# The score and softmax front of one chunk moved between two halves of the next chunk's projection stage

## What was changed

`emit_A2a` is cut in two after the matmuls that broadcast the decay (L555); its rest, with the three silus (L563 to L565), the making of `stb` and the transposes of K with their copy, becomes `emit_A2tail`. `chainB` is cut in two after the exp of the softmax (L740); its rest, the reciprocal and the making of `qtb`, becomes `chainB2`. For head 0 of chunk c-1 the first half of `chainB` is now emitted before `emit_A2tail(c)` and `chainB2` after it. For head 1 and for the last chunk of a pass the two halves follow one another as before. No instruction is added, removed or resized.

```diff
@@ emit_A2a
                     S.inc(i, "pe")
                 mk_dc = S.val("pe")
+
+                M[c]["dc"] = mk_dc
+
+            def emit_A2tail(c):
+                pp = c % 2
+                sl2 = pp * 512
+                gi = hpg * nch + c
+                mk_proj = mk_proj_hist[gi]
+                mk_dd = M[c]["dd"]
+                mk_dc = M[c]["dc"]
 
                 @block.scalar
                 def _(sc, mk_proj=mk_proj, sl2=sl2):
...
@@ chainB
                     i = sc.activation(out=eok[:], in_=okf[:], func=AF.Exp,
                                       bias=smcol[:, 0:1], accum_out=smcol[:, 1:2])
                     S.inc(i, "sc")
-                mk_eok = S.val("sc")
-
-                @block.vector
-                def _(v, hs=hs, mk_eok=mk_eok):
+                M[c][f"eok{h}"] = S.val("sc")
+
+            def chainB2(c, h):
+                sl2 = (c % 2) * 512
+                hs = sl2 + h * 256
+
+                @block.vector
+                def _(v, hs=hs, mk_eok=M[c][f"eok{h}"]):
                     S.wait(v, "sc", mk_eok)
                     i = v.reciprocal(out=smcol[:, 2:3], in_=smcol[:, 1:2])
...
@@ the loop over the chunks
                 emit_A2a(c)
                 if c >= 1:
                     chainB(c - 1, 0)
+                emit_A2tail(c)
+                if c >= 1:
+                    chainB2(c - 1, 0)
...
                     chainA(c - 1, 1, M[c - 1]["qtTv0"])
                     chainB(c - 1, 1)
+                    chainB2(c - 1, 1)
```

More of the change, by code:

```diff
@@ L888, in build_nc @@
                 chainB(cl, 0)
+                chainB2(cl, 0)
                 chainC(cl, 0, stc)
@@ L893, in build_nc @@
                 chainB(cl, 1)
+                chainB2(cl, 1)
                 chainC(cl, 1, stc)
```

## The computation

```python
xn = layernorm(x)
q, k, v = silu(xn @ Wq.T), silu(xn @ Wk.T), silu(xn @ Wv.T)
f = log_sigmoid(xn @ Wf.T) / 8.0;  s = 1.0 - exp(f)
# per head, over time t
S1 = S1 * exp(f_t)[None, :] + k_t[:, None] * s_t[None, :];  ok_t = q_t @ S1
qv_t = softmax(ok_t)
S2 = S2 * exp(f_t)[:, None] + s_t[:, None] * v_t[None, :];  ov_t = qv_t @ S2
o = silu(ov);  attn = (rmsnorm(o) * g_w) @ Wo.T
out = x + attn + ffn(xn)      # ffn: int8 activations, ternary weights
```

## Baseline

| | |
|---|---|
| median of 3 runs | 5661.5 us (5661.09 to 5663.82) |
| the profiled execution: its own time | 5668.32 us |
| span of its slowest core | 5666.5 us (cores: 5643.9 to 5666.5 us) |
| PE busy | 2245.9 us (40%) |
| DVE busy | 2156.6 us (38%) |
| ACT busy | 1436.4 us (25%) |
| POOL busy | 292.8 us (5%) |
| chain that ended last, by engine | PE 26%, DMA 25%, DVE 24%, ACT 15%, issue 9% |

### One profiled run, no edit

One profiled execution on the slowest core, in us unless ns is written; L12 is line 12 of the kernel. 1 busy time (PEld: TensorE's weight loads), 2 busy tenths in 40 slices (PEclk: granted clock), 3 DMA queues, 4 the chain that ended last, 5 costly groups with the idle time before them and its releaser, 6 DMA issues.

```text
span 5666.5 us, 37041 instructions; the slowest of 8 cores (5643.9 to 5666.5 us)
## 1 busy us (share of the span) xinstructions
PE 2245.9 (40%) x10534; PEld 1017.1 (18%) x10534; DVE 2156.6 (38%) x4980; ACT 1436.4 (25%) x2000; POOL 292.8 (5%) x487
## 2 busy tenths in 40 slices
PE   0000344444444244444444436433644265515563
PEld 0000222222222122222222212101211021102211
DVE  4444444444444444444444433222332223132412
ACT  0000344444444244444444413001300021002200
POOL 0001000000000000000000000110011000100010
PEclk9999766666666566666666667556865586557756
DMA  7766200000000300000000032221223222312131
GB/s 242 276 222 193 47 20 19 21 18 22 17 23 10 78 23 17 23 17 23 17 23 17 4 100 78 74 78 60 75 69 92 55 74 63 104 45 78 56 99 50
DMA packets 201142, 371.51 MB, mean 66 GB/s; under 512 B 127216, under 2 KB 135408, under 8 KB 193776
## 3 DMA queue, kind: packets, MB, share of 16 engines
q0 software_dynamic: 67056, 230.72, 13.4%
q1 hardware_dynamic: 133888, 138.43, 8.8%
HBM read 314.58 MB, written 41.94 MB: 63 GB/s over the span
## 4 chain that ended last, share of the span: by engine, by line
PE 26%; DMA 25%; DVE 24%; ACT 15%; issue 9%; DVEq 1%; SPq 0%; ACTq 0%; POOLq 0%; POOL 0%
DMA wdslab<-wdq_s 6%; PE pd L1335 4%; PE pd L1141 4%; DMA wslab<-wuq_s 4%; DMA wslab<-wgq_s 3%; PE pd L1147 3%; PE ps_f L490 3%; ACT L740 3%; DVE tmpu L634 2%; PE pd L1488 2%; DVE s1b L651 2%; DVE s1f L648 2%; DMA wtmp<-wdT 2%; DVE tmpu L639 2%; ACT L563 1%
## 5 line engine op out<-in xcount | busy, mean ns | idle before, releaser
L1335 PE MATMUL pd<-wdslab,gcvt 128*128 128x512 bf16 x1024 | 444.2, 587 | 361.4 <-DMA wdslab<-wdq_s 232.1
L490 PE MATMUL ps_f<-wf_b,xnT 128*128 128x512 bf16 x512 | 226.1, 621 | 746.0 <-DVE s2b L661 514.9
L1141 PE MATMUL pd<-xqTg,wslab 128*128 128x512 bf16 x1024 | 294.5, 440 | 434.1 <-DMA wslab<-wuq_s 355.6
L441 ACT ACT_TABLE_LOAD x64 | 82.1, 1283 | 1154.2 <-DVE lncol L434 1154.2
L1159 ACT ACT_TABLE_LOAD x128 | 164.2, 1283 | 658.1 <-PE pd L1147 658.1
L827 ACT ACT_TABLE_LOAD x128 | 164.2, 1283 | 625.2 <-DVE eok L819 625.2
L1177 DVE TENSOR_TENSOR guT<-pd,sgT 128x512 f32<-128x512 f32 x128 | 88.5, 692 | 594.3 <-ACT sgT L1159 594.3
L1323 DVE CAST gcvt<-guqT 128x256 bf16<-128x256 int8 x256 | 74.4, 293 | 584.8 <-PE pd L1335 584.8
L762 PE MATMUL ps_m<-identb,qtb 128*128 128x128 bf16 x256 | 47.6, 289 | 534.4 <-DVE qtb L750 534.4
L1147 PE MATMUL pd<-xqTg,wslab 128*128 128x512 bf16 x1024 | 259.3, 399 | 0.0
L1028 ACT ACT_TABLE_LOAD x16 | 20.5, 1283 | 856.9 <-DVE lncol L1021 856.9
(11 more groups left out here) (188 smaller groups left out, 4994.2 us busy)
## 6 DMA issues: line engine op xcount, KB each, us to landing
wdslab<-wdq_s POOLq DMA_DIRECT2D x256, 256.0 KB, 2.9
wtmp<-wgT SPq DMA_DIRECT2D x16, 2048.0 KB, 11.2
wtmp<-wuT SPq DMA_DIRECT2D x16, 2048.0 KB, 10.8
wtmp<-wdT SPq DMA_DIRECT2D x64, 512.0 KB, 4.5
xin<-x POOLq DMA_DIRECT2D x64, 512.0 KB, 4.9
wslab<-wgq_s POOLq DMA_DIRECT2D x32, 1024.0 KB, 6.1
wslab<-wuq_s POOLq DMA_DIRECT2D x32, 1024.0 KB, 6.3
wgq_s<-wqb POOLq DMA_DIRECT2D x8, 1024.0 KB, 15.1
```

The source lines that it names most:

```text
L490: i = t.matmul(out=dst_ps[:], lhsT=xnTs(dc), rhs=wsb[:, dc * 512:(dc + 1) * 512], start=(dc == 0), stop=(dc == 7))
L1141: i = t.matmul(out=pdg[:, 0:512], lhsT=wslab[:, gbase + dc * 512 + isl * 128: gbase + dc * 512 + (isl + 1) * 128], rhs=xqTg[:, dc * GTOK:( ...
L1335: i = t.matmul(out=pd[sg * 2 + bi2][:, half * 512:(half + 1) * 512], lhsT=gcvt[:, ppd * 256 + bi2 * 128: ppd * 256 + (bi2 + 1) * 128], rhs ...
```

## On the chip

Change in run time: +1.8%.

| | before | changed |
|---|---|---|
| median | 5662.06 us (8 runs, 5658.76 to 5673.95) | 5763.02 us (8 runs, 5755.49 to 5778.78) |
| ratio to before | 1 | 1.0179, 95% interval 1.0166 to 1.0193 |
| span of the profiled execution | 5666.5 us | 5757.7 us |
| ACT busy, instructions | 1436.4 us, 2000 | 1436.8 us, 2000 |

The change costs 101 us, 1.63 us in each of the 62 chunks (31 in each of two passes) that it touches. ACT does the same work in the same busy time; what grew is waiting. The changed file is longer, so the lines have moved: the silus are at L573 to L575 (before L563 to L565), the transposes at L601 (L591), okf at L729 (L719), the exp at L750 (L740), the reciprocal at L762 (L748) and the matmul with `qtb` at L776 (L762).

The account below looks back on a forecast made before the run. The prediction took the mixer loop as bound by a serial chain across ACT, PE and DVE, no engine busy half the time. 62 chunks at 1.55 us more add 96 us to 5661.5: 5758 us, 8 in 10 between 5736 and 5777.

Parts of the forecast that it names:

- The chain: Mixer loop, serial waits between ACT, PE and DVE per chunk: reciprocal and qtb end 1.5 us later, 1.55 us with the clock.
- the first VectorE step of the softmax (okf): Softmax front, no longer waiting for the silus: okf can start near 1524.3, 1.03 us after the decay matmul starts.
- ScalarE was free for the silus: ACT in program order: idles 2.8 us, runs the exp block, is free for the silus at about 1527.25.
- the transposes at the lower clock: K transposes on PE: after some 6 us idle they may run at the lower clock, another 0.05 us.
- Reciprocal and `qtb` behind KTb: DVE order in the softmax: reciprocal and qtb stand behind KTb and add 0.90 us, ending at 1532.4 instead of 1530.86.
- The table load: Softmax exp on ACT: its load stays although exp follows exp, as each block of code loads; 1.28 us each in feed-forward.
- The rival case of the prediction: Exp load vanishes from the path: each chunk loses only 0.2 to 0.3 us, about 5672 us; within 0.2% given 0.04.

## Review

### Why the prediction was right

**The main cause.** The change moved the softmax's exp on ScalarE in front of the three silus. ScalarE took its instructions in the order of the program: in the traced chunk the last input of the silus was finished at 1597.25, and their table load began at 1601.94. And the silus are on the chain of waits that sets the time of a chunk: they release the transposes of K on TensorE and the copy to `KTb` on VectorE, which the next step of the softmax head, the matmul with `qtb`, has to wait for too. With the exp in front, ScalarE idles 2.67 us for the maximum that the exp needs, then spends 1.28 us on a table load and 0.61 us on exp and its accumulator, before the silus may start. With that exp alone put back behind the silus, and all else left where the change put it, the kernel took 5502.12 us, 0.9704 of the time before, where the changed one took 1.0179 of it. The cost of 101 us is thus not in the hoisted matmuls and VectorE work: with the exp out of the silus' way, that hoisting gains 158 us, and the exp's place in front of the silus takes 261 us (5763.02 against 5502.12).

**The chain, forecast to lengthen by 1.5 us per chunk plus 0.05 for the clock.** In the traced chunk it grew by 1.70 us (7.59 to 9.29 us between the matmul that broadcasts the decay and the matmul with `qtb`), in the mean of the 62 chunks by 1.60 us (7.71 to 9.31), and the medians give 101/62 = 1.63. The pieces came as forecast: the first VectorE step of the softmax (okf) began 0.98 us after the start of the decay matmul (forecast 1.03), ScalarE was free for the silus 3.97 us after it (forecast 3.98), and reciprocal, `qtb` and the hand-over to TensorE took 0.89 us (0.90).

**The term that was too small: the transposes at the lower clock.** The four transposes of K were put at 0.05 us more and took 0.58 us instead of 0.38. TensorE's granted clock in the changed kernel's chunk, by stretches (columns: stretch, its length in us, busy time and count of PE, PEld, DVE, ACT and POOL, then the clock as a share of 2.4 GHz):

```profile
1598.30:1598.90 0.60, 0.55 (x4) 0.21 (x3) 0.00 (x0) 0.00 (x0) 0.00 (x0) 1.00 0.00 0
1598.90:1600.50 1.60, 0.00 (x0) 0.00 (x0) 1.34 (x5) 0.47 (x1) 0.00 (x0) 1.00 0.00 0
1600.50:1602.00 1.50, 0.00 (x0) 0.00 (x0) 0.60 (x1) 1.47 (x4) 0.00 (x0) 0.56 0.00 0
1602.00:1603.50 1.50, 0.00 (x0) 0.00 (x0) 0.00 (x0) 1.49 (x2) 0.00 (x0) 0.50 0.00 0
...
1605.00:1605.70 0.70, 0.58 (x4) 0.35 (x4) 0.00 (x0) 0.00 (x0) 0.00 (x0) 0.50 0.00 0
```

TensorE does nothing from 1598.9 on; the clock is 1.00 at first, 0.56 in the stretch from 1600.5, and 0.50, that is 1.2 GHz, when the transposes come. In the chunk that was traced before the change it was still 1.00 under them (same columns):

```profile
1525.80:1526.50 0.70, 0.70 (x7) 0.42 (x7) 0.21 (x1) 0.00 (x0) 0.00 (x0) 1.00 0.00 0
```

The 0.15 us above the forecast for this term is the whole gap between 1.55 and 1.70 us in the traced chunk; no run isolated it. But that chunk was one of the quick ones before. Over the 62 chunks of the profiled core the four transposes took 0.38 us in 38 chunks before the change and 0.52 us or more in 20, the rest between; in the changed kernel they took 0.58 or 0.59 us in all 62. The mean grew from 0.45 to 0.59 us, by 0.14. So the term was too small by 0.09 us in the mean, and the chain before, read from a quick chunk as 7.59 us, was 7.71 in the mean: the two slips work against each other, and that the forecast of 1.55 us lies so near the mean growth of 1.60 is to that extent luck. The price of the lower clock, 0.20 us, could be read from the trace of before.

**Reciprocal and `qtb` behind KTb, forecast to add their 0.90 us to the chain.** Right: in the changed kernel they take 0.89 us behind KTb. With both put in front of the silus' half of the projection stage as well, the chain shortened by 0.66 us, since the hand-over to TensorE stays, and the kernel took 5710.03 us, ratio 1.0081.

**The table load, forecast to stay although exp now follows exp.** This decided the size, and it was the one point read from another stage: in the feed-forward, silu after silu, each in a block of code of its own (a function under `@block.scalar`), loads 128 times. It held: 128 loads of 1283 ns at the exp as before. With the exp written into the block of the four decay exps that come before it on ScalarE, in the same order, the loads fell to 66 and the kernel took 5684.92 us, ratio 1.0046. The Trainium skill states the placement, in "ScalarE activation tables: per-element evaluation and per-set limits", section "Table sets in the compiler and the runtime": "The back end places the table loads per block". This case's traces agree, if each block of this program counts as one there: 128 loads with the exp in a block of its own, 66 with it in the block of the decay exps. The rival case of the prediction, the load vanishing from the path and a time about 5672 us, is in effect that run. It lost 0.42 us in the traced chunk (8.01 against 7.59), half of it the transposes at the lower clock (0.58 against 0.38), and 0.32 us in the mean of the 62 (8.03 against 7.71), somewhat more than the 0.2 to 0.3 stated there.

### What to carry to other kernels

To start one stage earlier on several in-order engines, check for each engine alone what its moved instruction now stands in front of and whether it comes with a wait: the hoisted matmuls and VectorE work here were worth 3% and the hoisted exp cost more than that. An instruction belongs behind others that are ready when its own input is not yet there; queued behind silus that ran while its input was being made, the exp lost little: its table load began 0.41 us after the end of the max, where with the exp in front of the silus it began 0.13 us after it. And before one chunk is taken as the measure of 62, compare a few: here the same four transposes took 0.38 us in some and 0.58 us in others. Before counting a table load as saved because two neighbours use the same function, look for a stage in which equal neighbours in separate blocks load or do not load.

### What the runs showed of the hardware

The transposes of K often ran at the lower clock even in the kernel with the exp alone put back, which took 5502.12 us. There they start 2.52 us after the start of the decay matmul (2.53 before the change), with 1.65 us of idle TensorE in front of them, and with the three `ps_i` matmuls of the softmax ahead of them instead of behind. In the traced chunk the four took 0.58 us. Its timeline gives this granted clock, by stretches (us, busy time and count of PE, PEld, DVE, ACT and POOL, then the clock):

```profile
1504.30:1505.00 0.70, 0.51 (x4) 0.21 (x3) 0.08 (x1) 0.69 (x2) 0.00 (x0) 1.00 0.00 0
1505.00:1506.40 1.40, 0.00 (x0) 0.00 (x0) 1.19 (x5) 1.32 (x4) 0.00 (x0) 0.96 0.00 0
1506.40:1507.10 0.70, 0.58 (x4) 0.34 (x4) 0.66 (x1) 0.70 (x1) 0.00 (x0) 0.50 0.00 0
```

The clock is 1.00 under the `ps_i` matmuls, 0.96 over the idle stretch and 0.50 under the transposes. In the chunk traced before the change TensorE had stood idle longer ahead of them, 2.09 us, and kept 1.00. That is one of two cases, though. Another chunk of the kernel before, after the same 2.09 us of idle time:

```profile
957.42 0.59 PE L591 MATMUL ps_m<-identb,Kb 128*128 128x128 bf16 x4 [2.09 <-ACT Vb L565]
...
955.40:957.40 2.00, 0.00 (x0) 0.01 (x1) 1.19 (x3) 1.75 (x4) 0.00 (x0) 0.91 0.00 0
957.40:958.10 0.70, 0.68 (x6) 0.64 (x7) 0.00 (x0) 0.00 (x0) 0.00 (x0) 0.50 0.00 0
```

The matmul with `qtb` came 7.84 us after the decay matmul there, against 7.59. The four transposes took 0.52 us or more in 20 of the 62 chunks before the change, in 43 with the exp alone put back, and in all 62 of the changed kernel, where TensorE idles 6.22 us before them. With the exp alone put back the lower clock cost the chain nothing: the matmul with `qtb` came 5.26 us after the decay matmul in the mean of either kind of chunk. Why the clock falls in some chunks and not in others was not tried.
